# Third stage's opening: key weights and first keys and values lead, first tokens quantised ahead of the weights, a count for each weight's load

### Which function is being tuned?

```python
def _dyn_quant(x):
    s = jnp.maximum(jnp.max(jnp.abs(x), axis=-1, keepdims=True) / 127.0, EPS)
    q = jnp.clip(jnp.round(x / s), -127.0, 127.0)
    return (q, s)
def _quant_weight(w):
    s = jnp.maximum(jnp.max(jnp.abs(w), axis=1, keepdims=True) / 127.0, EPS)
    q = jnp.clip(jnp.round(w / s), -127.0, 127.0)
    return (q, s)
def _w8a8_linear(x, w, b):
    qx, sx = _dyn_quant(x)
    qw, sw = _quant_weight(w)
    y = jnp.einsum('bnc,oc->bno', qx, qw) * (sx * sw[:, 0])
    return y + b
...
q = _w8a8_linear(x, wq, bq).reshape(B, N, H, D).transpose(0, 2, 1, 3)
k = (cond @ wk.T + bk).reshape(B, L, H, D).transpose(0, 2, 1, 3)
v = (cond @ wv.T + bv).reshape(B, L, H, D).transpose(0, 2, 1, 3)
scores = jnp.einsum('bhnd,bhld->bhnl', q, k) * inv_sqrt_d + mask[:, None]
attn = jax.nn.softmax(scores, axis=-1)
o = jnp.einsum('bhnl,bhld->bhnd', attn, v)
o = o.transpose(0, 2, 1, 3).reshape(B, N, C)
return _w8a8_linear(o, wo, bo)
...
x = x + _L0_xattn_ref(_layernorm(x, axis=-1), ctx_2048, mask_1xSxS2_ff0, ...)
x = x + _L0_ffn_ref(_layernorm(x, axis=-1), ...)
x = x + _L1_xattn_ref(_layernorm(x, axis=-1), ctx_2048, mask_BxSxS2_ff0, ...)
x = x + _L1_ffn_ref(_layernorm(x, axis=-1), L1_ffn_factors, L1_ffn_bias)
```

### What does the change do?

The four weight loads get a count each, and their order becomes keys, queries, values, output, with the first tokens and the first context between them; the wait for VectorE's padding ahead of the first context load moves to TensorE. TensorE turns the key weights first, then makes the first keys, turns the value weights, makes the first values, turns the query weights, makes the row scales, and only then the queries, with the output weights turned between. All 16 turned chunks are emptied by ScalarE alone. VectorE normalises and quantises the first tokens ahead of the weights, which it quantises one after the other rather than together. The row scales use score banks (`sc`) where they used `pj`. In the second stage a counter that only the DMA queue's program added to (`passed_sp`) is replaced by the one that other engines add to (`passed`); that part of the diff is left out here.

```diff
...
 SLOTS = [[0, 1], [0, 1], list(range(TAIL))]
 
 
+WEIGHTS = (1, 2, 0, 3)
+WEIGHTS_AHEAD = {("K", -1, 0): DC, ("V", -1, 0): 2 * DC, ("qT", -1): 3 * DC, ("qq", -1): 4 * DC}
+
+
 def around(part, j):
 
     return part < 2 or j < TAIL - 1, part > 0 or j > 0, part > 0
...
 def order_c(part):
     todo = []
     if part == 0:
-        todo += [("qT", -1), ("q", -1), ("qq", -1)]
-        todo += [("K", -1, 0), ("K", -1, 1), ("V", -1, 0), ("K", -1, 2), ("V", -1, 1)]
+        todo += [("w", 1), ("K", -1, 0), ("K", -1, 1), ("w", 2), ("V", -1, 0), ("K", -1, 2), ("V", -1, 1)]
+        todo += [("w", 0), ("sw", -1), ("qT", -1), ("w", 3), ("q", -1), ("qq", -1)]
     for j in SLOTS[part]:
         ahead, behind, two = around(part, j)
         only = lambda use, *keys: list(keys) if use else []
...
         half = lambda b: tb[b][:].bitcast(BF16)
 
         made, const, pad_set, passed = sem("made"), sem("const"), sem("pad_set"), sem("passed")
-        w_ld, v_ld = sem("w_ld"), sem("v_ld")
-        w_a, int_set, sw_full, sw_set, wt_free0, wt_free1, wt_full0, wt_full1 = (sem(n) for n in (
-            "w_a", "int_set", "sw_full", "sw_set", "wt_free0", "wt_free1", "wt_full0", "wt_full1"))
-        wt_full, wt_free = [wt_full0, wt_full1], [wt_free0, wt_free1]
+        w_ld, v_ld = [sem("w_ld" + n) for n in ("q", "k", "v", "o")], sem("v_ld")
+        w_a, int_set, sw_full, sw_set, wt_free, wt_full = (sem(n) for n in ("w_a", "int_set", "sw_full", "sw_set", "wt_free", "wt_full"))
         c_ld, x_ld, m_ld, o_st = ([sem(f"{n}{k}") for k in range(2)] for n in ("c_ld", "x_ld", "m_ld", "o_st"))
         ln_a, mv_set, std_set, xint_set, xb_set = (sem(n) for n in ("ln_a", "mv_set", "std_set", "xint_set", "xb_set"))
         t_full, t_free = [sem("t_full0"), sem("t_full1")], [sem("t_free0"), sem("t_free1")]
...
             def load_context(b, k):
                 sp.dma_start(cT[:, k].rearrange("p c e -> p (c e)"), ctxT[bass.ds(b, 1)].rearrange("o p c -> (o p) c")).then_inc(c_ld[k], 16)
 
-            for n, w in enumerate((wq, wk, wv, wo)):
-                sp.dma_start(w_raw[n][:], w.rearrange("(c p) d -> p c d", p=P)).then_inc(w_ld, 16)
+            def load_weight(n, w):
+                sp.dma_start(w_raw[n][:], w.rearrange("(c p) d -> p c d", p=P)).then_inc(w_ld[n], 16)
+
+            load_weight(1, wk)
             sp.dma_start(x_in[:, 0, :], x2[0]).then_inc(x_ld[0], 16)
+            load_weight(0, wq)
+            load_context(0, 0)
+            load_weight(2, wv)
+            load_weight(3, wo)
             for dst, src, n in ((bq_r, bq, S), (bv_r, bv, EW), (bo_r, bo, S), (mix_r, mix_b, S)):
                 sp.dma_start(dst[:], src.partition_broadcast(n)).then_inc(v_ld, 16)
             with nc.allow_non_contiguous_dma(reason="a bias vector as columns, 2 KB once"):
                 sp.dma_start(bk_c[:], column(bk, P)).then_inc(v_ld, 16)
-            sp.wait_ge(pad_set, 1)
-            load_context(0, 0)
             sp.dma_start(msk[:, 0, :], mask[0]).then_inc(m_ld[0], 16)
             load_context(1, 1)
             sp.dma_start(x_in[:, 1, :], x2[1]).then_inc(x_ld[1], 16)
...
         @block.scalar
         def _(act):
             act.wait_ge(const, 3)
-            for n in range(8):
-                act.wait_ge(wt_full[0], n + 1)
-                w, c = divmod(2 * n, DC)
-                dst = (wkT, wvT, wqT, woT)[w]
-                src = tb[0][:] if w < 2 else half(0)[:, 0:D]
-                nc.scalar.copy(dst[:, c, :], src).then_inc(wt_free[0], 1)
-            act.wait_ge(v_ld, 80)
+
+            def evict_weight(w):
+
+                for c in range(DC):
+                    n = WEIGHTS.index(w) * DC + c
+                    act.wait_ge(wt_full, n + 1)
+                    src = tb[n % 2][:] if w in (1, 2) else half(n % 2)[:, 0:D]
+                    nc.scalar.copy((wqT, wkT, wvT, woT)[w][:, c, :], src).then_inc(wt_free, 1)
 
             def ln_root(n):
                 act.wait_ge(mv_set, n + 1)
...
                 nc.scalar.copy(oh[:, i, :], pj_bank(part, key)[:, 0:S]).then_inc(pj_freed(part, key), 1)
 
             ln_root(0)
+            evict_weight(1)
+            act.wait_ge(v_ld, 80)
+            evict_key(0, 0, -1, 0)
+            evict_key(0, 0, -1, 1)
+            evict_weight(2)
+            evict_key(0, 0, -1, 2)
+            evict_weight(0)
             evict_queries(0, 0, -1)
-            for i in range(3):
-                evict_key(0, 0, -1, i)
+            evict_weight(3)
 
             def body(part, g):
                 for j in SLOTS[part]:
...
             dve.sem_inc(s_free, 4)
             for b in range(2):
                 dve.sem_inc(pj_free[b], 1)
-            dve.wait_ge(w_ld, 64)
             dve.wait_ge(const, 3)
 
-            for n, w in enumerate((w_raw[0], w_raw[3])):
+            def weight_ints(n, w):
+
+                base = n * 5
+                dve.wait_ge(w_ld[3 * n], 16)
                 nc.vector.tensor_reduce(w_max[:, n, :], w[:], AX.X, ALU.max, apply_absolute_value=True).then_inc(w_a, 1)
-            dve.wait_ge(w_a, 2)
-            nc.vector.tensor_scalar(w_s[:], w_max[:], 1.0 / 127.0, 1e-8, ALU.mult, ALU.max).then_inc(w_a, 1)
-            dve.wait_ge(w_a, 3)
-            nc.vector.reciprocal(w_r[:], w_s[:]).then_inc(w_a, 1)
-            dve.wait_ge(w_a, 4)
-            for n, w in enumerate((w_raw[0], w_raw[3])):
-                dve.wait_ge(int_set, n)
+                dve.wait_ge(w_a, base + 1)
+                nc.vector.tensor_scalar(w_s[:, n, :], w_max[:, n, :], 1.0 / 127.0, 1e-8, ALU.mult, ALU.max).then_inc(w_a, 1)
+                dve.wait_ge(w_a, base + 2)
+                nc.vector.reciprocal(w_r[:, n, :], w_s[:, n, :]).then_inc(w_a, 1)
+                dve.wait_ge(w_a, base + 3)
+                if n:
+                    dve.wait_ge(int_set, n)
                 for c in range(DC):
                     nc.vector.tensor_scalar(w_t[:, c, :], w[:, c, :], w_r[:, n, c:c + 1], 127.0, ALU.mult, ALU.min)
                     last = nc.vector.tensor_scalar(diag[:, n, c, :], ident[:], w_s[:, n, c:c + 1], None, ALU.mult)
                 last.then_inc(w_a, 1)
-                dve.wait_ge(w_a, 5 + 2 * n)
+                dve.wait_ge(w_a, base + 4)
                 nc.vector.tensor_scalar(w_t[:], w_t[:], -127.0, MAGIC, ALU.max, ALU.add).then_inc(w_a, 1)
-                dve.wait_ge(w_a, 6 + 2 * n)
+                dve.wait_ge(w_a, base + 5)
                 nc.vector.tensor_scalar(w_int[:, n], w_t[:], MAGIC, None, ALU.subtract).then_inc(int_set, 1)
-            for n in range(8):
-                if n == 4:
-                    for m in range(2):
-                        dve.wait_ge(sw_full, m + 1)
-                        nc.vector.tensor_copy(sw[:, m, :], pj[m][:]).then_inc(sw_set, 1)
-                dve.wait_ge(wt_full[1], n + 1)
-                w, c = divmod(2 * n + 1, DC)
-                dst = (wkT, wvT, wqT, woT)[w]
-                src = tb[1][:] if w < 2 else half(1)[:, 0:D]
-                nc.vector.tensor_copy(dst[:, c, :], src).then_inc(wt_free[1], 1)
-            dve.wait_ge(sw_set, 2)
-            dve.wait_ge(v_ld, 80)
+
+            def row_scales():
+                for m in range(2):
+                    dve.wait_ge(sw_full, m + 1)
+                    nc.vector.tensor_copy(sw[:, m, :], sc[m][:]).then_inc(sw_set, 1)
+                dve.wait_ge(sw_set, 2)
 
             def quantise_scale(src, biggest, scale, recip, a, n):
 
...
             norm_rest(0, 0)
             query_scale(0)
             query_ints(0)
+            weight_ints(0, w_raw[0])
+            weight_ints(1, w_raw[3])
+            dve.wait_ge(v_ld, 80)
+            evict_value(0, 0, -1, 0, 0)
+            evict_value(0, 0, -1, 1, 0)
+            row_scales()
             norm_first(1, 1, 0)
             query_row(0, 0, -1, 0)
             evict_query(0, 0, -1, 0)
-            evict_value(0, 0, -1, 0, 0)
-            evict_value(0, 0, -1, 1, 0)
 
             def body(part, g):
                 for j in SLOTS[part]:
...
         @block.tensor
         def _(pe):
             pe.wait_ge(const, 3)
-            pe.wait_ge(w_ld, 64)
-            for n in range(16):
-                w, c = divmod(n, DC)
-                b = n % 2
-                if n >= 2:
-                    pe.wait_ge(wt_free[b], n // 2)
-                if w == 2 and c == 0:
-                    pe.wait_ge(int_set, 2)
-                    for m in range(2):
-                        for a in range(DC):
-                            last = nc.tensor.matmul(pj[m][:, a * P:(a + 1) * P], ones[:], diag[:, m, a, :], start=True, stop=True)
-                        last.then_inc(sw_full, 1)
-                for a in range(DC):
-                    if w < 2:
-                        last = nc.tensor.transpose(tb[b][:, a * P:(a + 1) * P], w_raw[1 + w][:, a, c * P:(c + 1) * P], ident[:])
-                    else:
-                        last = nc.tensor.transpose(half(b)[:, a * P:(a + 1) * P], w_int[:, w - 2, a, c * P:(c + 1) * P], ident_h[:])
```

(44 more changed lines are left out.)

### What does the profiler show before the change?

The page is one execution under the profiler, slowest core; times in us unless marked ns, Lnnn a source line. Parts: engine busy times, 40 slices in busy tenths (PEclk is TensorE's granted clock), DMA queues, the critical chain, the costliest instruction groups (busy, mean ns, idle before and its releaser), DMA issues. The chain is left out here.

```text
span 4351.8 us, 62583 instructions
## 1 busy us (share of the span) xinstructions
PE 4085.3 (94%) x19148; PEld 2238.1 (51%) x19148; DVE 2515.8 (58%) x6162; ACT 1878.9 (43%) x4055; POOL 312.9 (7%) x225
## 2 busy tenths in 40 slices
PE   7999999999999999999994999996699999999998
PEld 3555555555555555555552444443455555555554
DVE  3644635536356264462635788885566666666665
ACT  2423424324244242432424666764354555554554
POOL 0000000000000000000001112112300000000000
PEclk9999999999999999999996999998899999999998
DMA  5103121031120311313003000001301111101110
GB/s 150 50 30 91 42 81 55 31 104 36 64 79 21 106 44 37 85 43 90 32 6 114 25 29 32 33 29 62 123 28 34 36 34 36 34 28 35 36 34 10
DMA packets 150608, 224.98 MB, mean 52 GB/s; under 512 B 8522, under 2 KB 77770, under 8 KB 149761
## 3 DMA queue, kind: packets, MB, share of 16 engines
q1 hardware_dynamic: 150401, 222.43, 16.7%
HBM read 178.96 MB, written 43.45 MB: 51 GB/s over the span
## 5 line engine op out<-in xcount | busy, mean ns | idle before, releaser
L1459 PE MATMUL b_o<-b_w_out,b_hT 128*128 128x512 f32 x800 | 350.6, 596 | 20.6 <-DVE b_y L1331 20.6
L796 PE MATMUL a_pj<-a_xT,a_wqo 128*128 128x400 f32 x1024 | 360.9, 505 | 6.5 <-issue 5.8
L832 PE MATMUL a_pj<-a_wv,a_cT 128*121 128x512 f32 x768 | 360.8, 592 | 0.0
L832 PE MATMUL a_pj<-a_wk,a_cT 128*121 128x512 f32 x768 | 354.3, 596 | 0.9 <-DVE a_cT L517 0.9
L2145 PE MATMUL c_pj<-c_wvT,c_cT 128*121 128x512 f32 x768 | 352.2, 595 | 0.0
L900 PE MATMUL a_pj<-a_qo,a_wqo 128*128 128x400 f32 x1024 | 350.0, 500 | 0.7 <-DVE a_qo L601 0.7
L2142 PE MATMUL c_pj<-c_cT,c_wkT 128*128 128x361 f32 x1024 | 344.0, 474 | 0.0
L1137 ACT ACTIVATE b_sgn<-b_w_raw,b_nt 128x2048 bf16<-128x2048 f32 x150 | 299.9, 1999 | 51.7 <-DVE b_nt L1264 34.4
L356 ACT ACTIVATE a_qo<-a_pj,a_bqw,a_qw 128x400 f32<-128x400 f32 x128 | 87.6, 685 | 501.4 <-PE a_pj L796 501.4
L1783 ACT ACTIVATE c_p<-c_p,c_low 100x361 f32<-100x361 f32 x512 | 301.6, 592 | 5.7 <-DVE c_low L2023 5.3
L342 ACT COPY a_pT<-a_tb 121x384 f32<-121x384 f32 x256 | 122.5, 479 | 412.9 <-PE a_tb L876 411.4
(11 more groups left out here) (260 smaller groups left out, 6310.7 us busy)
## 6 DMA issues: line engine op xcount, KB each, us to landing
a_wqo<-in_L_xattn_Wq_dram SPq DMA_DIRECT2D x32, 1024.0 KB, 5.1
a_wqo<-in_L_xattn_Wo_dram SPq DMA_DIRECT2D x32, 1024.0 KB, 5.3
ctxT<-a_cT SPq DMA_DIRECT2D x32, 726.0 KB, 3.9
c_cT<-ctxT SPq DMA_DIRECT2D x32, 726.0 KB, 4.8
a_c_in<-in_ctx_dram SPq DMA_DIRECT2D x32, 484.0 KB
c_f_in<-in_L_ffn_factors_dram SPq DMA_DIRECT2D x8, 1024.0 KB, 5.6
a_c_in<-in_ctx_dram SPq DMA_DIRECT2D x32, 238.0 KB
a_x_in<-in_x_dram SPq DMA_DIRECT2D x8, 800.0 KB
```

The costliest lines, as they stand in the source:

```text
L796: last = nc.tensor.matmul(pj_bank(part, u)[:, 0:GT], wq_set(h // 4)[:, c, h % 4 * HD:(h % 4 + 1) * HD], xT[:, c, :], start=c == 0, stop=c ...
L832: last = nc.tensor.matmul(out, cT[:, jn % 2, c, e * EW:(e + 1) * EW], w[:, c, :], start=c == 0, stop=c == DC - 1)
L1459: mm = nc.tensor.matmul(ob[:], hT[:, m, :], w_out[:, m, :], start=m == 0, stop=m == NC_ - 1)
```

### How long did it take before?

| what | us |
|---|---|
| median of 3 runs | 4351.81 |
| the profiled execution's own time | 4353.57 |
| its span in the profile | 4351.8 |
| TensorE busy | 4085.3 (94%) |
| VectorE busy | 2515.8 (58%) |
| ScalarE busy | 1878.9 (43%) |
| GpSimd busy | 312.9 (7%) |

### What happened to the run time?

Change in run time: -0.36%.

The changed kernel takes 4337.6 us (median of 8 runs, 4333.69 to 4340.02) against 4353.41 us for the kernel before in the same comparison (8 runs, 4347.69 to 4357.06). The ratio is 0.9964, with a 95% interval of 0.9953 to 0.9975: 15.8 us faster, with some 4.8 us either way. The forecast was 4331 us, with a range of 4322 to 4342.

The account below looks back on a forecast made before the run. The prediction took TensorE's waits in the third stage's opening to lie on the path setting the end: first scores about 25 us earlier, about 5 given back to VectorE stalls, net some 20, so 4331 us, range 4322 to 4342.

Parts of the forecast that it names:

- The path and its waits: Third stage's opening only: TensorE waits 22.84, 12.57 and 13.38 us, the last two wholly on the path; key weights some 9 sooner.
- The first scores: End of the third stage's opening: first scores start near 3084 instead of 3108.7, about 25 us earlier.
- The bias vectors: Opening: biases, queued behind all four weights and a context, let no key be emptied until an estimated 3054 us.
- Keys and values under VectorE's quantising: Opening: keys and values, with the first scores a 16.8 us stretch alone, move into the time VectorE quantises.
- What is given back: First slot: second sequence's quantising falls among GpSimd's sums, holding VectorE up to 9 us and TensorE about 5.

### Why was the prediction right, and where it missed?

The main cause of the measured 15.8 us is that TensorE hardly stands still any more in the opening behind VectorE's queue: its waits of 12.57 us for a chunk that VectorE emptied behind its quantising of weights, and of 13.38 us for the first tokens, which VectorE quantised behind these chunks, are gone. The largest single part is that ScalarE empties every turned chunk. With only that left of the change (all else as before but for the order of the loads, the banks of the row scales, and the weights quantised and turned one after the other) the kernel was 10.1 us faster than before and the opening, from the first weight's issue to the first scores, 64.7 us instead of 75.6. With the separate counts of the weight loads added it was 14.4 us faster and the opening 55.4. The new places of the keys, the values and the first tokens bring the opening to 50.7 us; their share in the total is 1.4 us by the medians and 5.2 by the traces up to the second slot, and the runs cannot size it closer. The parts stand in for each other: with every second chunk emptied by VectorE again and the rest of the change kept, TensorE waited 17.60 us for such a chunk, and still the kernel was 12.15 us faster than before and its opening 60.5 us.

**The path and its waits: right.** The prediction put the change in the opening alone and named three waits of TensorE there: 22.84 us for all weights, 12.57 for a chunk that VectorE emptied, 13.38 for the first tokens. After the change the last two are gone and the first is 14.42 us, 8.4 less, where some 9 were forecast.

**The first scores: right, and to a fraction of a microsecond by luck.** Forecast near 3084 us in the profile, measured 3083.76, against 3108.72 before: 25 us sooner. Two errors cancel in it: the bias vectors came 2.5 us later than estimated (3056.48 for 3054), and the work behind them took 27.3 us instead of 30.

**The bias vectors: right as a wait, not as the only limit.** The prediction had the keys held for them, and ScalarE waited for them 12.57 us. But with the biases loaded ahead of the last two weights, the first scores came only 0.8 us sooner in the trace: VectorE's queue was the next limit.

**Keys and values under VectorE's quantising: only a part of them moved there.** The prediction moved the keys and values, which before filled the 16.8 us just ahead of the first scores, into the time in which VectorE quantises. Only the first two keys went there, 5.10 us from 3044.09 on. As these keys could not be emptied before the biases had come, the values began at 3060.67, when the quantising had ended (3059.7). With TensorE's old order put back (queries first) and the rest kept, the opening was 5.2 us longer, far from the 16.8. The new order, keys and values ahead of the queries, brings costs of its own: a wait of 7.96 us behind the biases, and the first values behind that wait, which took 6.68 us at a granted clock of 0.55, where they took 3.60 at 1.00 before. The first tokens' new place was worth 0.2 us in the opening: with them quantised behind the weights again, and VectorE still free of chunks, they were done before GpSimd's sums begin.

**What is given back: the waits right in size, TensorE's clock left out, and that is the step that missed.** The prediction took two operations on the second tokens to be held beside GpSimd's sums, for up to 9 us of VectorE, and TensorE to wait about 5 us for it. That came. Three were held, for 4.37, 0.93 and 4.61 us, some 8.5 more than they take later in the trace, and between the first and the fourth scores of the first slot TensorE stood still for 5.35 us instead of 1.10, in the main in one wait of 4.25 for a bank that VectorE empties. But this stretch was 8.2 us longer than before (30.96 against 22.75). The other 4.0 are TensorE's own busy time: the same 141 matmuls took 25.61 us at a granted clock of 0.83, before the change 21.65 at 1.00. The prediction had no term for that.

Of these 4.0 us, 2.4 hang on the sums. Behind the wait of 4.25 us the granted clock was 0.50 (1.2 GHz), and the third scores took 1.54 us instead of 0.87. With all sums but the first cut to 64 of their 2048 columns that wait was gone, the matmuls took 23.22 us at 0.93 and the stretch 24.32 us, so the sums account for 6.6 of the 8.2 in all. The other 1.6 come with the new order. The first slot now begins at 0.51, behind short steps with waits between, where before it began right behind 16.8 us of unbroken work. In all five traces with the new order, that with the sums cut among them, the time from the first to the second scores was 8.43 to 9.77 us at a granted clock of 0.69 to 0.80; in all four in which keys and values come right ahead of the first slot, it was 6.85 to 6.86 at 1.00. No run changed the clock by itself.

So 25 less 5 was forecast and 25 less 8.2 came: 16.7 us in the traces and 15.8 in the medians, 4337.6 us instead of 4331.

VectorE's stretched operations end with the sum beside them (3097.18 + 4.61 = 3101.8; the sums end at 3092.32 + 9.18 = 3101.5). The Trainium skill, in "SBUF — State Buffer", section "Who interferes with whom", tells of a port pair that VectorE and GpSimd share, held whole by whichever instruction came first; it names element-wise operations with a scalar and additions of two operands in SBUF as such that can ask for it, and reductions as such that do not. The traces agree: the first kind took 4.37 and 4.61 us, the addition of the query bias, with TensorE's old order put back, 4.23 instead of 0.69, while a reduction beside a sum kept its 0.68 us.

### What carries over to other kernels?

An engine that empties banks for TensorE should not have long work of its own queued ahead of them; look at which queue a releaser sits in, not only at how busy it is. A change of several parts is taken apart both one part at a time and several at once, since parts can stand in for each other: here one part alone brought 10.1 of the 15.8 us, everything but it 12.15, and two together 14.4. And when an opening gets shorter, ask what the work behind it will now run beside, and at what clock TensorE will begin it: a third of these 25 us was given back, most of it to sums that used to end before the first slot began; half of it, in part behind these same sums, was matmuls at a lower granted clock.

### What did the runs show of the hardware?

Whether the operation that normalises the second tokens is held beside a GpSimd sum hung in these traces on which of the two started first, to a fraction of a microsecond. It took 0.55 us when it began 0.40 us ahead of a sum (3088.56 against 3088.96, with TensorE's old order put back and the first tokens behind the weights). It took 4.37 when it began 0.44 behind one (3087.52 against 3087.08, in the changed kernel), and 4.74 when it began 0.06 behind one (3098.97 against 3098.91, with ScalarE's emptying alone left of the change). A few tenths of a microsecond in the arrival of a factor matrix can thus change one VectorE operation by some 4 us.
